# Attention products that wait for the copies of their turned weights quarter by quarter

### What does this kernel compute?

```python
def attention(q, k, v, mask):
    scores = jnp.einsum('bhqd,bhkd->bhqk', q, k) / jnp.sqrt(jnp.float32(HD))
    scores = scores * mask - 10000.0 * (1.0 - mask)
    probs = jax.nn.softmax(scores, axis=-1)
    return jnp.einsum('bhqk,bhkd->bhqd', probs, v)
...
ctx = merge_heads(attention(split_heads(q), split_heads(k), split_heads(v), ltor_mask))
attn_out = ctx @ w_ao + b_ao
x = hidden_states + attn_out
```

### What does the change do?

In the products of the first pair of samples, the loop over the quarters `r4` is put outside the loop over `t`, and the wait for all four copies ahead of the products is replaced by one wait ahead of each quarter, for that quarter's copy. The second pair has the same order of loops and no waits. The number of products and their operands stay the same.

```diff
-                pe.wait_ge(*at(g, "pt_a", 2 * a + 2))
-                pe.wait_ge(*at(g, "pt_v", 2 * a + 2))
                 vals = (vbd, vbd2)[a][g]
                 for p in range(PAIRS):
-                    for t in range(CT):
-                        for r4 in range(4):
+                    for r4 in range(4):
+                        if p == 0:
+                            pe.wait_ge(*at(g, ("pt_a", "pt_v")[r4 % 2], 2 * a + r4 // 2 + 1))
+                        for t in range(CT):
                             hp = t * 4 + r4
                             for b2 in range(2):
                                 last = mm(R[g][p][L * b2:L * b2 + L, hp * 2 * KV:(hp + 1) * 2 * KV], ptb[g][:, r4, 2 * p + t, L * b2:L * b2 + L],
```

### Where does the old version spend its time?

The page is one execution under the profiler, slowest core; times in us unless marked ns, Lnnn a source line. Parts: engine busy times, 40 slices in busy tenths (PEclk is TensorE's granted clock), DMA queues, the critical chain, the costliest instruction groups (busy, mean ns, idle before and its releaser), DMA issues.

```text
span 349.3 us, 6455 instructions; the slowest of 8 cores (344.3 to 349.3 us)
## 1 busy us (share of the span) xinstructions
PE 304.7 (87%) x2430; PEld 223.1 (64%) x2430; DVE 218.4 (63%) x489; ACT 179.6 (51%) x488; POOL 123.0 (35%) x128
## 2 busy tenths in 40 slices
PE   2698999999799999999986999976798679797893
PEld 2575676676447777755554678835576557586781
DVE  1456655643756368989765559998758975484103
ACT  2059788877567566636932344426134444363342
POOL 6035644554353734242430430051027711450200
PEclk9999999999999999999998999996999989999998
DMA  8998920000000000000000000000000000000001
GB/s 174 280 286 221 339 65 3 1 2 0 2 0 2 2 2 0 2 0 3 0 3 0 0 2 0 2 2 0 3 0 2 3 0 2 2 0 2 0 0 63
DMA packets 6511, 12.82 MB, mean 37 GB/s; under 512 B 3408, under 2 KB 5584, under 8 KB 5968
## 3 DMA queue, kind: packets, MB, share of 16 engines
q1 hardware_dynamic: 6192, 11.96, 12.2%
q10 hardware_dynamic: 288, 0.44, 0.5%
HBM read 11.87 MB, written 0.52 MB: 35 GB/s over the span
## 4 chain that ended last, share of the span: by engine, by line
PE 66%; DVE 16%; ACT 7%; issue 6%; DMA 2%; SPq 1%; POOL 1%; DVEq 0%; ACTq 0%; POOLq 0%
PE psum L476 10%; PE psum L499 9%; PE psum L517 8%; PE psum L534 6%; PE psum L540 5%; PE psum L788 4%; PE psum L795 3%; PE psum L642 3%; ACT p L883 3%; DVE av L1350 2%; PE psum L470 2%; PE psum L482 2%; DMA fold_w<-in_wts_dram 2%; PE psum L757 2%; PE psum L528 1%
## 5 line engine op out<-in xcount | busy, mean ns | idle before, releaser
L1086 POOL TENSOR_TENSOR p<-p,rs 128x512 f32<-128x512 f32 x64 | 66.5, 1059 | 89.3 <-DVE rs L1250 89.3
L883 ACT ACTIVATE p<-psum,nm 128x256 f32<-128x256 f32 x128 | 59.2, 478 | 21.2 <-DVE nm L1242 16.3
L1242 DVE TENSOR_REDUCE nm<-psum 128x2 f32<-128x512 f32 x64 | 41.7, 679 | 27.8 <-PE psum L476 27.5
L499 PE MATMUL psum<-wts,p 128*128 128x128 f32 x256 | 39.0, 285 | 2.1 <-ACT pt L840 2.1
L499 PEld LDWEIGHTS psum<-wts,p 128*128 128x128 f32 x256 | 28.7, 144 | 16.9 <-issue 12.5
L476 PE MATMUL psum<-c_n,q 64*128 64x256 f32 x128 | 38.1, 424 | 1.2 <-ACT q L865 0.9
L476 PE MATMUL psum<-c_w,q 64*128 64x256 f32 x128 | 37.9, 423 | 0.6 <-ACT p L883 0.5
L840 ACT ACTIVATE pt<-psum 128x512 f32<-128x512 f32 x48 | 28.1, 602 | 19.3 <-PE psum L499 19.2
L517 PE MATMUL psum<-pt,v 128*64 128x256 f32 x256 | 31.6, 386 | 0.0
L476 PEld LDWEIGHTS psum<-c_n,q 64*128 64x128 f32 x128 | 23.2, 199 | 6.3 <-ACT q L865 2.2
L883 ACT ACTIVATION_READ_ACCUMULATOR p<-psum,nm 128x1 f32 x128 | 26.8, 210 | 0.0
(11 more groups left out here) (202 smaller groups left out, 604.9 us busy)
## 6 DMA issues: line engine op xcount, KB each, us to landing
wts<-in_wts_dram SPq DMA_DIRECT2D x1, 3072.0 KB, 19.0
wts<-in_wts_dram SPq DMA_DIRECT2D x1, 2240.0 KB, 16.4
wts<-in_wts_dram SPq DMA_DIRECT2D x1, 1664.0 KB, 8.6
wts<-in_wts_dram SPq DMA_DIRECT2D x1, 1536.0 KB, 10.4
x_n<-in_x_dram SPq DMA_DIRECT2D x4, 128.0 KB, 5.2
c_n<-in_ctx_dram SPq DMA_DIRECT2D x4, 128.0 KB, 4.7
c_w<-in_ctx_dram SPq DMA_DIRECT2D x4, 128.0 KB, 4.9
out_dram<-xh SPq DMA_DIRECT2D x2, 256.0 KB, 2.2
```

The costliest lines, as they stand in the source:

```text
L499: last = tr(turn_bank(i)[:, kt * C + qt * P:kt * C + (qt + 1) * P], p0[:, i % 4, qt, kt * P:(kt + 1) * P], ident)
L883: last = A(p0[:, i % 4, qt, :], use_banks(u)[e][:, qt * C:(qt + 1) * C], ACT.Exp, bias=nm0[:, i % 8, qt:qt + 1], accum_out=rs0[:, i % 8, q ...
L1086: GT(p, p, rs0[:, i % 8].unsqueeze(2).to_broadcast([P, 2, C]), ALU.mult).then_inc(l0_div, 1)
L1242: V.tensor_reduce(nm0[:, i % 8, :], two(use_banks(u)[e]), AX, ALU.max, negate=True).then_inc(l0_max, 1)
```

### How fast was the old version?

| what | us |
|---|---|
| time, median of 3 runs | 352.64 (349.84 to 357.07) |
| the profiled execution's own time | 351.08 |
| its span, slowest core | 349.3 |
| spans of the 8 cores | 344.3 to 349.3 |
| TensorE busy | 304.7 (87%) |
| VectorE busy | 218.4 (63%) |
| ScalarE busy | 179.6 (51%) |
| GpSimd busy | 123.0 (35%) |

### What was predicted before the run?

The chain of waits through TensorE's products was taken to bound the time, with at most 0.77 us gained per place; 0.77 + 0.35 + 0.15 = 1.3 us from 352.64 gave 351.3 us, range 348.3 to 354.5.

### What happened to the run time?

The edit cost 0.65% of the run time.

The changed kernel took 353.02 us (median of 14 runs) where the kernel before took 350.90 us (median of 14). The ratio is 1.0065, with a 95% interval of 1.0049 to 1.0081: slower by 2.1 to 2.3 us, clear of the noise. Forecast were 351.3 us from 352.64, 1.3 us faster.

A forecast was written before the change was run, and what follows sets the result against it.

The forecast's parts named there:

- the first group's second attention: Products at 277.00 us: VectorE is never idle and the chain goes through its mask products and maxima; gain forecast: nothing.
- the first group's first attention: At 247.06 us: the first reciprocal comes after 0.17 us of VectorE idle time; gain forecast: 0.15 us.
- three quarters of the first pair's products: At each of four attentions: these matmuls can run while the last copy is under way, gaining 0.77 us at most.
- The sum of 1.3 us: Total gain reaching the end from the four attentions: 0.77 + 0.35 + 0.15 us and nothing, 0.4% of the time.
- the second group's first attention: Products at 288.37 us: VectorE is idle only 0.16 and 0.22 us before its two reciprocals; gain forecast: about 0.35 us.
- its second the rest: Second group's second attention, 315.09 us: VectorE is idle 1.31 us before its reciprocal; gain forecast: the full 0.77 us.
- The risk that was named: Added waits break TensorE's weight-load stream: twelve at 0.14 us cost 1.7 us, leaving 353.0 us; one chance in four.

### Why was the prediction wrong?

The change lets TensorE start the products of four small attentions (two groups of samples, two attentions each) quarter by quarter, as each of four copies of the turned softmax weights lands, instead of waiting for all four. The prediction sized what this gives at each of them, 0.77 + 0.35 + 0.15 + 0 = 1.3 us, named the cost of the added waits as the risk, and forecast 351.3 us from 352.64. It became 2.1 us slower (350.90 to 353.02 us, ratio 1.0065).

**The main cause.** TensorE's clock fell to half where the change left it idle for longer. At the first group's second attention the wait is not removed but moved: the next work of TensorE hangs on VectorE and ScalarE, which did not get earlier, so 1.06 us of idle time behind the products became 1.86 us. Behind it the granted clock of TensorE fell to half on all eight cores of the profiled execution, where it had on two before, on three of them for twice as long. With quarter waits at this place alone the kernel took 352.95 us (one run), with a mean span of single cores of 348.9 us against 347.1 before, and the whole change has 348.9 us too. With the whole change and that gap filled by ten useless turnings the fall was gone from all eight cores and the mean span was 346.3 us. The time of the kernel came down less, to 351.6 us (median of three runs), as on two cores the clock also fell behind the first group's first attention, near 252 us, where 0.23 us of idle time had become 1.02. With that gap filled as well no core fell at either place (near 252 us that is 0 of 8 cores against 1 to 3 of 8 in the three kernels with the gap open), and two runs took 349.6 and 350.5 us beside 351.0 before.

**What one fall costs.** Take the stretch of TensorE's work from the second group's group normalisation (L703) to the projection behind the last of the four attentions (L540), on cores whose clock had done the same up to the first group's second attention. It took 77.95 us before and 77.66 us with the whole change. These are its ends on core 6 before and core 1 after:

```profile
239.49 0.81 PE L703 MATMUL psum<-ge,wts 32*128 32x128 f32 x8 [2.85 <-DVE ge L1382]
317.44 1.99 PE L540 MATMUL psum<-wts,kvrg 128*128 128x256 f32 x8 [0.69 <-ACT kvrg L840]
```

```profile
239.58 0.81 PE L703 MATMUL psum<-ge,wts 32*128 32x128 f32 x8 [2.84 <-DVE ge L1382]
317.24 1.99 PE L540 MATMUL psum<-wts,kvrg 128*128 128x256 f32 x8 [0.69 <-ACT kvrg L840]
```

With quarter waits at the second group only it took 76.63 us, and with them at the first group's second attention only 78.97 us. So the gain is 1.3 us and one fall near 280 us costs 1.0 us; a core with that fall alone still came out 0.3 us ahead. The fall of double length costs more, 2.5 us: 78.71 us on core 7 after, where a like core with both gaps filled took 76.22. A fall near 252 us costs 1.5 us (79.10 us with the gap near 280 us filled against 77.58 on a like core with both filled), and one near 319 us makes the last projection 1.6 us longer. The time is that of the slowest core, though. In the 14 runs of the change 33 of 104 cores had a mean clock of 0.973 or more and spans of 346.7 us in the mean, no longer than before (347.1 and 347.4 us); the 71 others, at 0.971 or less, where none of 96 cores of the kernel before stood, took 349.6 (47 cores at 0.966 to 0.971) and 350.6 us (24 below that). In the profiled execution the cores at 0.973 or more are the five with the single fall, and those below are the three with the double one. In the profile the slowest core has the fall near 252 us, the double one near 280 and one near 319, and there the last projection took 3.58 us for 2.01.

**The steps of the prediction, one by one.**

- That three quarters of the first pair's products, 0.77 us, can run ahead of the last copy: right at three of the four places. At the last attention TensorE passes from the turnings to the products without idle time where it had 0.87 us. At the first group's second attention only one quarter ran ahead (0.43 us), then TensorE waited 0.55 us for VectorE's copy of the next.
- The sum of 1.3 us: right in size. With both gaps filled, a core took 76.22 us over the stretch above, the like of it before 77.53: 1.31 us. Its parts were off: the second group's first attention brought 0.52 us (by the start of L534 behind it), where 0.35 were forecast, and its second the rest, 0.79 (forecast 0.77). The first group's first attention gave nothing, where 0.15 were forecast: the scores of the group's next attention started 33.0 us after L703 in both kernels, on like cores. That the sum came out is partly luck, since these two misses cancel.
- That at the first group's second attention, whose products began at 277.00 us, the change is worth nothing, because VectorE is never idle there and holds the chain: this is the step that failed. It is true that nothing is gained there, but the idle time moved from before the products to behind them, and the sum put that at nothing and held the speed of TensorE constant. Measured were half the clock behind these products on 8 of 8 cores instead of 2, and a cost of 1.0 us for a single and 2.5 us for a double fall.
- The risk that was named, 0.14 us for each of twelve added waits, giving 353.0 us: not seen. With the new order of the loops alone the kernel took 351.62 us against 351.46, and the stretch above took 77.53 to 78.03 us on cores without a fall near 280 us, against 77.53 to 77.97 on such cores before. All twelve added waits, with both gaps filled, took 76.22 us over this stretch, and the six at the second group alone 76.21 on a like core. That the measured 353.02 us is close to this risk's 353.0 is luck: it was 0.4 us above the assumed 352.64, and the kernel before took 350.90.

The Trainium skill, in "TensorE: Matmul & The Clock Gate", section "A second HAM failure mode: psum-queue depth-cycling", tells of a kernel in which TensorE idles briefly and often between groups of matmuls and its clock goes back and forth between the two levels. The traces here agree: the fall followed idle pieces of 0.55, 1.86 and 1.03 us with short bursts between them.

**Not settled.** The fall near 319 us came on three cores of the profiled execution, just those with the double fall near 280, and on none of the cores counted in five other kernels (the order alone, the quarter waits at one, two and three places, the gap near 280 us filled), but on one core of the kernel with both gaps filled, which had no fall near 280. Behind those products the idle pieces are as before (0.45 and 0.69 us), only the 0.87 us ahead of them is gone. Why the clock falls there on some cores was not tried. Nor was it tried why, with both gaps filled, the half clock in the last 10 us of the kernel lasted about 6 us instead of about 4; it took back little, as the work from the last projection on took 30.5 us in the mean (without the core that fell near 319 us) against 30.3 before. Which cores get the double fall near 280 us is open too. Every core ran at half clock near 240 us, on some about twice as long as on others: the five cores with the single fall had the long one there, and two of the three with the double fall had the short one, while the third had also fallen near 252. So a core's earlier falls may be part of it; no run varied them.

### What carries over to other kernels?

Before taking a wait off an engine, ask what its next work waits for: if that does not get earlier, the idle time is moved, not removed, and one long idle piece may stand where there were two shorter ones. For TensorE this has a price of its own where the work is already thin: look at the granted clock in stretches of a few microseconds behind the place, on all cores, since the slowest core sets the time. Take the change only where the work behind it follows: here at the second group's two attentions alone, 348.2 to 350.3 us beside 351.0, while all four places gave 353.0.

### What did the runs show of the hardware?

- Near 280 us TensorE's clock fell to half with no single idle piece longer than 1.86 us between the end of the fall near 240 us and this one (changed kernel, core 1), and on core 5 of the kernel before with none longer than 1.60 us.
- It is a matter of cores and runs: with the same program and the same idle pieces, the double fall came on three of eight cores, and the fall near 252 us on 1, 3 and 2 of 8 in three kernels that all have 1.02 us of idle there.
- A turning of a constant tile, whose result nobody reads, keeps the clock up: ten of them, 1.31 us, took the fall near 280 us from 8 of 8 cores to 0 of 8.
